# First attention: the next pair's loads in thirteen parts, and a TensorE turn of the first head's row in every fourth step

**Trace summary.** How to read it: one execution, slowest core, us unless ns; L and a number is a source line. 1 busy time by engine, 2 the same in 40 slices (tenths; PEclk the granted TensorE clock), 3 DMA queues, 4 the chain that set the end, 5 groups by cost and what they waited for, 6 DMA issues and landing times. The chain is left out here.

```text
span 1383.8 us, 20925 instructions
## 1 busy us (share of the span) xinstructions
PE 1209.6 (87%) x7037; PEld 725.7 (52%) x7037; DVE 975.0 (70%) x2159; ACT 650.9 (47%) x1290; POOL 592.5 (43%) x344
## 2 busy tenths in 40 slices
PE   5899999999999989999985899996799987966465
PEld 2344554555545545455543566663477666845344
DVE  4887887878878878788882544447477787264896
ACT  3665656665655646566560222222577772002221
POOL 1776676676667656676770000000133332020143
PEclk9999999999999999999997799997899996576697
DMA  5468667675676766756663000001000001010000
GB/s 165 116 147 211 148 148 196 148 204 147 151 197 146 193 148 151 201 145 147 152 147 86 23 23 12 23 12 31 2 2 1 3 1 47 9 37 1 1 8 23
DMA packets 73607, 129.87 MB, mean 94 GB/s; under 512 B 22556, under 2 KB 37856, under 8 KB 73456
## 3 DMA queue, kind: packets, MB, share of 16 engines
q1 hardware_dynamic: 69186, 115.63, 33.3%
q10 hardware_dynamic: 4320, 12.98, 3.1%
HBM read 26.64 MB, written 1.23 MB: 20 GB/s over the span
## 5 line engine op out<-in xcount | busy, mean ns | idle before, releaser
L431 POOL TENSOR_TENSOR probs<-probs,row_inv 128x1024 f32<-128x1024 f32 x256 | 479.3, 1893 | 213.6 <-DVE row_inv L385 213.6
L439 ACT ACTIVATE probs<-probs,neg_max 128x1024 f32<-128x1024 f32 x256 | 293.6, 1148 | 268.9 <-DVE neg_max L381 268.8
L381 DVE CUSTOM_DVE_ANT_0 probs<-scores,bias_table 128x1024 f32<-128x1024 f32 x256 | 301.3, 1212 | 31.4 <-PE scores L271 29.6
L337 PE MATMUL out_ps<-probsT,v 128*64 128x256 f32 x2048 | 256.0, 393 | 28.0 <-issue 21.1
L271 PE MATMUL scores<-kT,qT 64*128 64x512 f32 x1024 | 254.4, 615 | 12.7 <-DVE neg_max L381 12.5
L391 DVE STREAM_TRANSPOSE flat<-probs 128x1024 f32<-128x1024 f32 x192 | 234.0, 1231 | 27.2 <-DMA probsT<-flat 27.1
L337 PEld LDWEIGHTS out_ps<-probsT,v 128*64 128x64 f32 x2048 | 141.3, 139 | 178.7 <-issue 104.6
L271 PEld LDWEIGHTS scores<-kT,qT 64*128 64x128 f32 x1024 | 88.2, 186 | 130.5 <-issue 74.3
L548 PE MATMUL hidden_ps<-XT,w 128*128 128x512 f32 x256 | 118.4, 605 | 0.6 <-DVE hidden L618 0.6
L721 POOL TENSOR_TENSOR l_probs_n<-l_probs,l_inv 128x1024 f32<-128x1024 f32 x32 | 60.5, 1892 | 112.6 <-DVE l_inv L847 112.6
L1068 POOL MEMSET XLT<- 128x64 f32 x4 | 0.4, 151 | 233.3 <-POOLq L115 233.3
(11 more groups left out here) (267 smaller groups left out, 1602.8 us busy)
## 6 DMA issues: line engine op xcount, KB each, us to landing
probsT<-flat SPq DMA_DIRECT2D x1024, 96.0 KB, 2.1
bias_table<-bias_vec ACTq DMA_DIRECT2D x12, 960.0 KB, 9.3
bias_table<-bias_vec SPq DMA_DIRECT2D x4, 960.0 KB, 7.8
w<-in_L_ffn_w SPq DMA_DIRECT2D x16, 128.0 KB, 2.1
X<-in_L_attn_x SPq DMA_DIRECT2D x2, 512.0 KB, 5.3
w2s<-in_L_ffn_w SPq DMA_DIRECT2D x8, 128.0 KB, 2.2
slot_rows<-rank_dram SPq DMA_DIRECT2D x2, 512.0 KB
out<-X SPq DMA_DIRECT2D x4, 256.0 KB, 2.3
```

The costliest lines, as they stand in the source:

```text
L337: last = pe.matmul(out_ps[h * DH:(h + 1) * DH, cols], v[:, b, kb, h * DH:(h + 1) * DH], probsT[:, slot, :, 2 * h:2 * h + 2, kb * BLOCK:(kb ...
L381: dve.tensor_tensor_reduce(probs[:, m % RING, h, :], scores[:, h, :], table[:, parity, h, t * P:t * P + SEQ], -1.0, 3e38, ALU.add, ALU.min ...
L431: pool.tensor_tensor(probs[:, m % RING, h, :], probs[:, m % RING, h, :], inv[:, m % RING, h:h + 1].broadcast_to([P, SEQ]), ALU.mult).then_ ...
L439: act.activation(probs[:, m % RING, h, :], probs[:, m % RING, h, :], ACT.Exp, bias=neg_max[:, m % RING, h:h + 1], scale=-1.0, accum_out=su ...
```

**Timings so far.**

| what | before |
|---|---|
| median of the timed runs | 1400.63 us |
| time of the profiled execution, its span | 1385.5 us, 1383.8 us |
| TensorE busy over the span | 1209.6 us (87%) |
| VectorE busy | 975.0 us (70%) |
| ScalarE busy | 650.9 us (47%) |
| GpSimd busy | 592.5 us (43%) |
| the VectorE transposes, L391 | 192 of 1231 ns, 234.0 us |
| the TensorE turns, L322 | 512 matmuls, 70.0 us busy |
| ScalarE's copies of them, L446 | 64 of 1007 ns, 64.4 us |
| the moves, L250 | 1024 DMAs of 96 KB, 2.1 us to landing |
| the table loads of pairs 2 to 7, L237 | 12 DMAs of 960 KB, 9.3 us to landing |
| from 115 to 190 us: TensorE, VectorE busy | 71.96 us, 60.12 us of 75 |
| from 115 to 190 us: DMA engines | 0.70 busy, 178 GB/s |

**Reference program.**

```python
def _L0_attn_ref(x, Wq, Wkv, Wo, bo, rel_emb):
    ...
    q = (x @ Wq).reshape(b, n, h, d).transpose(0, 2, 1, 3)
    kv = x @ Wkv
    k, v = jnp.split(kv, 2, axis=-1)
    ...
    dots = jnp.einsum('bhid,bhjd->bhij', q, k) * scale
    dots = dots + _rel_bias(rel_emb, n)[None]
    attn = jax.nn.softmax(dots, axis=-1)
    out = jnp.einsum('bhij,bhjd->bhid', attn, v)
    out = out.transpose(0, 2, 1, 3).reshape(b, n, h * d)
    return out @ Wo + bo

x = x + _L0_attn_ref(_layernorm(x, axis=-1), ...)
```

**Modification.** The next pair's loads are issued by ScalarE's queue in 13 parts, one in each of the first 13 steps of a pair: three weight blocks, then ten parts of the two tables of 384 columns each. TensorE turns the first head's row only in steps 0, 4, 8, ...; in the other even steps VectorE transposes it and the moves carry it, so that every second group moves four rows instead of three. `flat` grows to four rows for each group, and the counts that the waits name follow.

```diff
--- before.py
+++ after.py
@@ -30,9 +30,9 @@
 class Shared:
     pass
 
-def toeplitz_rows(vec, head):
-    row = vec[ds(head, 1), 0:TABLE_W]
-    return bass.AP(row.tensor, row.offset, [[1, P], [1, TABLE_W]])
+def toeplitz_rows(vec, head, first=0, width=TABLE_W):
+    row = vec[ds(head, 1), first:first + width]
+    return bass.AP(row.tensor, row.offset, [[1, P], [1, width]])
 
 def backwards(tensor, last, n):
     ap = tensor[:, last:last + 1]
@@ -186,11 +186,13 @@
     PER_GROUP, GROUP_RING, FLAT_RING = 2, 3, 2
     GQ, GROUPS = PER_GROUP * P, STEPS // PER_GROUP
     PV_LAG = 4
-    FLAT_ROWS = 3
+    TURN_EVERY = 4
     BLOCK = 32
     QUADS, PER_QUAD = P // BLOCK, SEQ // (P // BLOCK)
     PROJ, V_PARTS, OUT_PARTS = 4, 2, 2
     COPIES = PROJ + V_PARTS
+    TABLE_PARTS = 5
+    TABLE_PART = TABLE_W // TABLE_PARTS
     sem = nc.alloc_semaphore
     weights_in, tables_in = [sem(f"w_in{i}") for i in range(2)], [sem(f"table_in{i}") for i in range(2)]
     projected, proj_copied = sem("projected"), sem("proj_copied")
@@ -203,7 +205,8 @@
     bo_in, bo_added = sem("bo_in"), sem("bo_added")
 
     def flat_rows(m, h):
-        return FLAT_ROWS * (m // 2) + (h if m % 2 == 0 else 1 + h + 1)
+        before = 2 * m - (m + TURN_EVERY - 1) // TURN_EVERY
+        return before + (h if m % TURN_EVERY == 0 else h + 1)
     with ExitStack() as held:
         W = held.enter_context(nc.sbuf_tensor("w_qkv", [P, 2, 3, P], FP32))
         table = held.enter_context(nc.sbuf_tensor("bias_table", [P, 2, 2, TABLE_W], FP32))
@@ -214,7 +217,7 @@
         neg_max = held.enter_context(nc.sbuf_tensor("neg_max", [P, RING, 2], FP32))
         sums = held.enter_context(nc.sbuf_tensor("row_sums", [P, RING, 2], FP32))
         inv = held.enter_context(nc.sbuf_tensor("row_inv", [P, RING, 2], FP32))
-        flat = held.enter_context(nc.sbuf_tensor("flat", [P, FLAT_RING, QUADS, FLAT_ROWS, PER_QUAD], FP32))
+        flat = held.enter_context(nc.sbuf_tensor("flat", [P, FLAT_RING, QUADS, 2 * PER_GROUP, PER_QUAD], FP32))
         probsT = held.enter_context(nc.sbuf_tensor("probsT", [P, GROUP_RING, QUADS, 2 * PER_GROUP, PER_QUAD], FP32))
         OT = held.enter_context(nc.sbuf_tensor("OT", [P, BATCH, SEQ], FP32))
         wo = held.enter_context(nc.sbuf_tensor("wo", [P, L0_PAIRS, DIM], FP32))
@@ -236,19 +239,30 @@
             for h in range(2):
                 queue.dma_start(table[:, parity, h, :],
                              toeplitz_rows(S.bias_vec, 2 * pair + h)).then_inc(tables_in[parity], 16)
+        def load_part(queue, pair, n):
+            parity = pair % 2
+            if n < 3:
+                source = (Wq[:, pair * P:(pair + 1) * P], Wkv[:, pair * P:(pair + 1) * P],
+                          Wkv[:, L0_HEADS * DH + pair * P:L0_HEADS * DH + (pair + 1) * P])[n]
+                queue.dma_start(W[:, parity, n, :], source).then_inc(weights_in[parity], 16)
+            elif n < 3 + 2 * TABLE_PARTS:
+                h, lo = (n - 3) % 2, (n - 3) // 2 * TABLE_PART
+                queue.dma_start(table[:, parity, h, lo:lo + TABLE_PART],
+                                toeplitz_rows(S.bias_vec, 2 * pair + h, lo, TABLE_PART)).then_inc(tables_in[parity], 16)
         def pv_steps(m):
             lag = m - PV_LAG
             return (lag // PER_GROUP, lag % PER_GROUP) if 0 <= lag < STEPS else None
         @block.sync
         def _(sp):
             def move(G):
-                sp.wait_ge(flat_turned, FLAT_ROWS * (G + 1))
+                sp.wait_ge(flat_turned, flat_rows(PER_GROUP * G + 1, 1))
+                rows = slice(1 if PER_GROUP * G % TURN_EVERY == 0 else 0, 2 * PER_GROUP)
                 if G >= GROUP_RING:
                     sp.wait_ge(pv_done, G - GROUP_RING + 1)
                 for src in range(QUADS):
                     for dst in range(QUADS):
-                        sp.dma_start(probsT[dst * BLOCK:(dst + 1) * BLOCK, G % GROUP_RING, src, 1:4, :],
-                                     flat[src * BLOCK:(src + 1) * BLOCK, G % FLAT_RING, dst, :, :]).then_inc(moved[G % 2], 16)
+                        sp.dma_start(probsT[dst * BLOCK:(dst + 1) * BLOCK, G % GROUP_RING, src, rows, :],
+                                     flat[src * BLOCK:(src + 1) * BLOCK, G % FLAT_RING, dst, rows, :]).then_inc(moved[G % 2], 16)
             load(sp, 0)
             sp.dma_start(bo_rows[:, :], bo.partition_broadcast(P)).then_inc(bo_in, 16)
             sp.dma_start(wo[:, :, :], Wo.rearrange("(a p) n -> p a n", p=P)).then_inc(S.wo_in, 16)
@@ -316,8 +330,8 @@
                 last.then_inc(out_projected, 1)
             def turn_probs(m):
                 pe.wait_ge(probs_scaled, 2 * m + 1)
-                if m >= PER_GROUP:
-                    pe.wait_ge(turned_copied, m // PER_GROUP)
+                if m >= TURN_EVERY:
+                    pe.wait_ge(turned_copied, m // TURN_EVERY)
                 for kb in range(KB):
                     last = pe.transpose(turned[:, kb * P:(kb + 1) * P], probs[:, m % RING, 0, kb * P:(kb + 1) * P],
                                         S.ident[:, :])
@@ -326,7 +340,7 @@
                 u = G * PER_GROUP // TILE_STEPS
                 b, slot = u % BATCH, G % GROUP_RING
                 if part == 0:
-                    pe.wait_ge(turned_copied, G + 1)
+                    pe.wait_ge(turned_copied, PER_GROUP * G // TURN_EVERY + 1)
                     pe.wait_ge(moved[G % 2], 256 * (G // 2 + 1))
                     pe.wait_ge(proj_copied, COPIES * (u + 1))
                     if G % 2 == 0 and G >= 2:
@@ -347,7 +361,7 @@
                 qk(m)
             for m in range(STEPS):
                 u, t = divmod(m, TILE_STEPS)
-                if m % PER_GROUP == 0:
+                if m % TURN_EVERY == 0:
                     turn_probs(m)
                 if t < COPIES and u + 1 < UNITS:
                     if t < PROJ:
@@ -370,11 +384,11 @@
                 u, t = divmod(m, TILE_STEPS)
                 parity = (u // BATCH) % 2
                 if t == 0 and u % BATCH == 0:
-                    dve.wait_ge(tables_in[parity], 32 * (u // 4 + 1))
+                    dve.wait_ge(tables_in[parity], 32 + 32 * TABLE_PARTS * (u // 4))
                 dve.wait_ge(scores_ready, m + 1)
                 if m >= RING:
-                    if (m - RING) % PER_GROUP == 0 and h == 0:
-                        dve.wait_ge(probs_turned, (m - RING) // PER_GROUP + 1)
+                    if (m - RING) % TURN_EVERY == 0 and h == 0:
+                        dve.wait_ge(probs_turned, (m - RING) // TURN_EVERY + 1)
                     else:
                         dve.wait_ge(flat_turned, flat_rows(m - RING, h))
                 dve.nop(nofuse=True)
@@ -386,9 +400,9 @@
             def turn_flat(m, h):
                 G, s = divmod(m, PER_GROUP)
                 dve.wait_ge(probs_scaled, 2 * m + h + 1)
-                if s == 0 and G >= FLAT_RING:
+                if s == 0 and (h == 0 or m % TURN_EVERY == 0) and G >= FLAT_RING:
                     dve.wait_ge(moved[G % 2], 256 * (G // 2))
-                dve.transpose(flat[:, G % FLAT_RING, :, 2 * h + s - 1, :].rearrange("p q (k j) -> p q k j", j=BLOCK),
+                dve.transpose(flat[:, G % FLAT_RING, :, 2 * h + s, :].rearrange("p q (k j) -> p q k j", j=BLOCK),
                               probs[:, m % RING, h, :].rearrange("p (k q j) -> p q k j", q=QUADS, j=BLOCK)).then_inc(flat_turned, 1)
             def add_out(u, part):
                 if u == 0 and part == 0:
@@ -409,7 +423,7 @@
                     bias_max(m + LOOK, 0)
                     bias_max(m + LOOK, 1)
                     invert_sum(m + LOOK, 0)
-                if (m + 1) % PER_GROUP == 1:
+                if (m + 1) % TURN_EVERY != 0 and m + 1 < STEPS:
                     turn_flat(m + 1, 0)
                 if m + LOOK < STEPS:
                     invert_sum(m + LOOK, 1)
@@ -440,7 +454,7 @@
                                scale=-1.0, accum_out=sums[:, m % RING, h:h + 1]).then_inc(exp_done, 1)
             def copy_turned(m):
                 G, s = divmod(m, PER_GROUP)
-                act.wait_ge(probs_turned, G + 1)
+                act.wait_ge(probs_turned, m // TURN_EVERY + 1)
                 if G >= GROUP_RING:
                     act.wait_ge(pv_done, G - GROUP_RING + 1)
                 act.activation(probsT[:, G % GROUP_RING, :, s, :].rearrange("p q (k j) -> p k q j", j=BLOCK),
@@ -474,12 +488,13 @@
                     exponent(m, h)
             for m in range(STEPS):
                 u, t = divmod(m, TILE_STEPS)
-                if m % PER_GROUP == 0:
+                if m % TURN_EVERY == 0:
                     copy_turned(m)
                 pair, step = divmod(m, TILE_STEPS * BATCH)
-                if step == 0 and 0 < pair < L0_PAIRS - 1:
-                    act.wait_ge(biased, 2 * TILE_STEPS * BATCH * pair)
-                    load(act, pair + 1)
+                if 0 < pair < L0_PAIRS - 1:
+                    if step == 0:
```

(2 more changed lines are left out.)

**Predicted.** The prediction took VectorE to set the pace in the first attention. Its terms, -4 (steps) - 19 (`flat` waits) - 9 (score waits) + 8 (larger moves), summed to -24 us, so 1377 us, range 1361 to 1403.

**Outcome.** Faster: a run takes 1.1% less time than it did.

The changed kernel took 1384.08 us (median; 1382.74 to 1387.71), the kernel before 1399.97 us in the same series (1399.11 to 1401.09): ratio 0.989, 95% interval 0.9869 to 0.9912. It is faster by 15.9 us. A second series on one chip gave 1386.51 against 1395.87 us, ratio 0.9929 (0.9896 to 0.9962), a gain of 9.4 us. Both intervals lie under 1.

What follows compares the result with a forecast made beforehand.

Steps and rivals of the forecast that it cites:

- VectorE sets the pace, TensorE keeps up.: First attention: VectorE works in order, hardly waiting for scores (14.4 us); TensorE is busy almost all the time but keeps up.
- 39 us of added transposes cost nothing, as they fill VectorE's wait for ScalarE; steps with two transposes are even shorter, -4 us.: First attention: 32 added VectorE transposes of 1.23 us fill a 0.98 us wait; 32 steps change by -0.12 us each.
- Spreading the loads saves 19 of 25.9 us of waits for `flat`.: First attention: most waits for `flat` follow table loads at a pair's start; spread over the steps they shrink, about -19 us.
- Fewer TensorE turns save 9 of 14.4 us of waits for scores.: First attention: 32 of 64 TensorE turns go, and with them most of VectorE's waits for scores, -9 us.
- The larger moves give 8 us back.: First attention: every second group moves 4 rows rather than 3, and SyncE's queue has little room, +8 us.

**Why the prediction was right in sign and range, and its gain too large.**

The prediction said 24 us less; 15.9 us less were measured, and 9.4 us less in a second series on one chip.

**The main cause of the measured gain** is the spread of the table loads, and it is SyncE's queue that turns it into time. With the loads in 13 parts alone the kernel took 1375.6 us against 1395.9 before in the second series, 20.3 us less. The second part of the change, the TensorE turn in every fourth step only, costs time: 18.0 us when made alone (1413.8 us), 10.9 us on top of the spread loads (1386.5 us). 20.3 less 10.9 are the 9.4 us.

**How it works.** The figures are of one trace of each kernel; "the loop" is the same stretch of nearly all of its 128 steps in each. In the first attention VectorE may refill a `flat` buffer only when the moves of two groups before have landed. SyncE issues these moves, 16 a group, one in 0.66 to 0.68 us in all kernels in which it issued all of them, so 16 x 0.668 = 10.7 us for a group of two steps. VectorE would need less: with the loads alone the loop of 61.2 groups took 654.1 us, and without its waits for `flat` (16.8 us) and for GpSimd (2.7 us) 10.4 us a group are left, an estimate. With the loads alone SyncE never waited in 660 us: its issuing is the pace of the loop. Every microsecond in which it has nothing to issue is then lost. A burst of two table loads of 960 KB makes moves land up to 9.1 us after their issue instead of 2.1; VectorE starts late (a wait for `flat` of 3.5 to 6.0 us behind each of the six bursts), and SyncE later stands still, 17.1 us in 660 in the kernel before and none with the loads spread. TensorE stands as well, and comes back at a lower clock: behind five of the six bursts its granted clock was 0.50 (1.2 GHz) for 3.4 to 6.9 us, and with the loads alone it stayed at 1.00 from 39 to 714 us of the trace.

The Trainium skill says in Perfetto Trace Analysis, section What "DMA-bound" means, that a kernel can be bound on the DMA sequencer, which shows as an issuing engine's track solid with DMA slices. The trace of the kernel with the loads alone agrees: 987 issues in 660 us and no wait.

**Step by step.**

- *VectorE sets the pace, TensorE keeps up.* Half right. TensorE did keep up, though it was busy 639 of the loop's 654 us with the loads alone: with half of its turns gone and the added rows not moved it was busy 618 us, and the loop was 2.2 us shorter. But VectorE did not set the pace alone. The prediction took SyncE's median duration of an issue, 0.59 us, for its rate, and got 9.5 us for a group where it had VectorE need 10.04, so room of 0.5 us. From one issue to the next it is 0.67 us on average, 10.7 us for a group, where VectorE needs 10.4 on average: there was no room. This is the step that failed. What SyncE's own queue waited for would have shown it: 14.7 us of 660 in the trace at hand.
- *39 us of added transposes cost nothing, as they fill VectorE's wait for ScalarE; steps with two transposes are even shorter, -4 us.* Right that they are free. On top of the spread loads VectorE's busy time in the loop grew by 29.9 us (transposes overlap their neighbours a little) and its wait for ScalarE fell by 30.6 us. With the added rows turned but not moved (TensorE multiplied old rows in their place) the kernel took 1374.1 us, no more than with the loads alone. The -4 us were -0.7.
- *Spreading the loads saves 19 of 25.9 us of waits for `flat`.* The mechanism is right. The loads alone cut those waits from 31.5 to 16.8 us, 14.7 us; a wait of 2.7 us for GpSimd came in. The rest is SyncE's pace: the waits went to none when ScalarE issued a quarter of the moves.
- *Fewer TensorE turns save 9 of 14.4 us of waits for scores.* Right in size, wrong in cause: the waits fell from 17.7 to 8.1 us with the loads alone, all turns still there. In the kernel before 7.9 of the 17.7 us lay within 14 us behind the six long waits for `flat`; behind one of 5.9 us VectorE waited 1.2 us for scores. TensorE's own record there shows why: it stood 4.3 us before products with the late rows and went on in the same moment as VectorE (317.06 and 317.07 us), its granted clock had fallen to 0.50, and sixteen products took 3.68 us rather than 1.95 before it came to the scores. Its idle time before such products was 20.1 us in the loop of the kernel before and 5.2 with the loads alone. The share of the clock in this was not tried by itself.
- *The larger moves give 8 us back.* Too little. With the whole change waits for `flat` rose by 15.7 us and the loop by 11.4 on top of the spread loads; with the loads in bursts they rose by 27.0 us and the loop by 15.1. The cause is the bytes as they meet SyncE's pace. Moves of 128 KB land in 2.8 us in the median rather than 2.2 (2.3 where the table loads stay in bursts), VectorE, which begins such a group one transpose earlier, is released late, and SyncE runs dry: 12.1 us of waits against none. With the fourth row turned but not moved SyncE waited 2.2 us and the kernel was back at 1374.1 us.

So -28 us were forecast for the waits and about -22 came in the loop (675.9 to 654.1 us, the first of an execution 5.6 us longer than the median of its kernel); -4 were forecast for the steps and -0.7 came; +8 were forecast as given back and +11 came. All three errors point the same way.

**Bytes or issues?** Both, and in this order. The issue rate is the floor: it did not follow the bytes (0.668 us per issue with 128 KB in half of the moves, 0.664 with 96 KB in nearly all), and when ScalarE issued four of each 16 moves, with all bytes in place and the DMA engines as busy (0.79), VectorE's waits for `flat` went from 32.5 us to none and the kernel took 1368.2 us. Of the 17 us between the two traces 11 lay in the loop, which came down to 654.2 us, no less than with the loads alone, as VectorE then waited longer for ScalarE; 6 lay at the end of the attention, where the last moves were issued sooner. The bytes decide how long SyncE stands still on top of that floor.

The Trainium skill says in DMA: Bandwidth & Descriptors, section Issuing engines are not separate DMA queues, that all issuers feed the same 16 DMA engines and that a second one saves only the sequencer's time to initiate, which is "usually small relative to the DMA itself". The trace agrees with the first half: SyncE's moves landed no sooner (3.9 and 2.6 us in the median rather than 2.8 and 2.2). For the second the measurement decides: 0.66 us an issue, beside 2.2 to 2.8 us to landing, was the floor of the loop.

**What stays open.** Why single executions of the kernel before differ by up to 20 us; in the two traces compared 10 of 16 us lay in this attention. And why one issue follows another in 0.67 us: moves of fewer, larger DMAs were not tried.

**What to carry to other kernels.**

Ask the trace what the queue that issues the DMAs waits for, and divide the time that it did not wait by its issues: where it hardly waits it is the bottleneck to suspect first, even if VectorE and TensorE look 83 and 98% busy (with the loads alone), and the median duration of an issue understates its share (0.59 against 0.67 us here). A burst of large loads on one queue costs time in the small moves on another, for whose landing other engines wait; the same bytes in parts, one a step, took most of that away, and VectorE's waits for ScalarE, which issues them, stayed at 81.0 us. And work moved to an engine's idle time is free only with its transfers: the transposes were, their rows in the moves were not.

**What the runs showed of the hardware.**

- SyncE's issues of moves of 32 partitions x 3 or 4 KB followed each other, its waits taken out, at 0.658 to 0.678 us on average in eight traces, whatever the bytes, the table loads beside them or a second issuing engine.
- Two loads of 960 KB raised the time to landing of the moves beside them from 2.1 us in the median to at most 9.1 us; ten of 192 KB, one a step, to at most 4.3 us, with moves of 96 KB in both.
- An issue on ScalarE's queue is not free for ScalarE: eight of them in four steps raised VectorE's waits for its exponentials from 50.4 to 65.7 us over the loop.
- TensorE's granted clock fell from 1.00 (2.4 GHz) to 0.50 (1.2 GHz) in a stretch in which TensorE stood 4.30 us, and sixteen products of the output (128x256) then took 3.68 us, against 1.95 us at 1.00.
